# Unit 0's spread in 32 products, unit 2's broadcast earlier, the mixes moved

**Profile.** One profiled execution on the slowest core, in us unless ns is written; L12 is line 12 of the kernel. 1 busy time (PEld: TensorE's weight loads), 2 busy tenths in 40 slices (PEclk: granted clock), 3 DMA queues, 4 the chain that ended last, 5 costly groups with the idle time before them and its releaser, 6 DMA issues.

```text
span 190.0 us, 5764 instructions; the slowest of 8 cores (170.2 to 190.0 us)
## 1 busy us (share of the span) xinstructions
PE 130.1 (68%) x2413; PEld 101.0 (53%) x2413; DVE 116.9 (62%) x333; ACT 87.4 (46%) x216; POOL 76.1 (40%) x71
## 2 busy tenths in 40 slices
PE   0000162877774099798968989979789899869882
PEld 0000141666553077577646858756576777757660
DVE  3999970889917907984815798076559933521221
ACT  2288842825570041582545255437615546427312
POOL 0096045330540735865364388456357430000000
PEclk9999999999999759999999996999999999987996
DMA  5530018010347111512431242245021120010000
GB/s 104 117 137 3 0 17 205 2 25 1 50 117 261 16 38 34 167 46 62 98 119 31 49 163 50 62 20 197 20 58 28 19 60 6 0 44 6 0 3 0
DMA packets 7373, 11.57 MB, mean 61 GB/s; under 512 B 4262, under 2 KB 4566, under 8 KB 7334
## 3 DMA queue, kind: packets, MB, share of 16 engines
q1 hardware_dynamic: 5350, 9.13, 16.2%
q0 software_dynamic: 1984, 1.97, 7.8%
HBM read 9.37 MB, written 0.05 MB: 50 GB/s over the span
## 4 chain that ended last, share of the span: by engine, by line
PE 50%; DVE 23%; issue 10%; DMA 5%; ACT 4%; another core or an unknown queue 4%; SPq 2%; ACTq 0%; DVEq 0%
PE hot_ps L1133 14%; PE pre L1183 13%; PE pool_bank L1203 5%; DVE rows L812 5%; PE turned L1156 5%; PE pre L1193 5%; DVE one_hot L788 4%; DMA hot_ids<-hot_cats 4%; DVE hidden L672 3%; PE pre L1156 2%; DVE hidden L669 2%; SPq L441 2%; ACT hidden L1013 2%; DMA ids_in<-ids 1%
## 5 line engine op out<-in xcount | busy, mean ns | idle before, releaser
L513 POOL DMA_INDIRECT rows<-emb_item,index x59 | 68.0, 1153 | 68.5 <-issue 23.4
L1013 ACT ACTIVATE hidden<-pre,bias_q 128x200 f32<-128x200 f32 x96 | 33.3, 429 | 34.2 <-PE pre L1183 28.0
L1133 PE MATMUL hot_ps<-cat_parts,one_hot 128*128 128x96 bf16 x720 | 39.2, 212 | 9.6 <-issue 5.9
L1133 PEld LDWEIGHTS hot_ps<-cat_parts,one_hot 128*128 128x128 bf16 x720 | 33.9, 101 | 16.2 <-issue 11.4
L1183 PE MATMUL pre<-seq_t,mix 96*32 96x200 f32 x768 | 37.5, 345 | 3.6 <-issue 2.2
L788 DVE TENSOR_SCALAR one_hot<-hot_ids,constants_in 128x512 bf16<-128x512 f16 (+8 forms) x91 | 38.1, 484 | 1.1 <-DMA hot_ids<-hot_cats 1.0
L812 DVE TENSOR_REDUCE rows<-hot_ps 128x160 f32<-128x480 f32 (+2 forms) x48 | 25.9, 566 | 19.6 <-PE hot_ps L1133 18.7
L1183 PEld LDWEIGHTS pre<-seq_t,mix 96*32 96x32 f32 x768 | 25.6, 113 | 13.2 <-issue 3.6
L822 DVE TENSOR_SCALAR logits<-pre,weights_in 128x200 f32<-128x200 f32 x8 | 3.4, 426 | 23.5 <-PE pre L1193 15.9
L1156 PE MATMUL turned<-constants_in,rows 128*128 128x128 f32 x64 | 10.1, 302 | 9.5 <-issue 8.1
L1203 PE MATMUL pool_bank<-rows,spread 128*16 128x96 f32 x400 | 13.2, 262 | 2.4 <-issue 2.1
(11 more groups left out here) (139 smaller groups left out, 147.5 us busy)
## 6 DMA issues: line engine op xcount, KB each, us to landing
hot_ids<-hot_cats SPq DMA_DIRECT2D x7, 800.0 KB, 8.3
seq_t<-seq_t SPq DMA_DIRECT2D x21, 64.0 KB, 3.1
rows<-emb_item,index POOLq DMA_INDIRECT x59
weights_in<-weights SPq DMA_DIRECT2D x1, 716.0 KB, 8.7
cat_f<-cat_table SPq DMA_DIRECT2D x1, 496.0 KB, 5.9
probs<-exps SPq DMA_DIRECT2D x28, 3.1 KB
ids_in<-ids SPq DMA_DIRECT2D x1, 200.0 KB, 2.6
constants_in<-constants SPq DMA_DIRECT2D x1, 187.5 KB, 3.2
```

What stands on the lines that cost most here:

```text
L513: pool.indirect_dma_start(dst, None, table, bass.IndirectOffsetOnAxis(ap=index.bitcast(U32), axis=0)).then_inc(done, 16 * tiles_done)
L1013: ins = nc.scalar.activation(hidden[s][:, r, :], pre[k % PRE_RING][:, j, 0:L], ACT.Relu, bias=bias[:, r:r + 1])
L1133: ins = mm(hot_ps[n % 2][:, i * D:(i + 1) * D], one_hot[half][:, block_at:block_at + P], cat_parts[:, BASES.index(base + j * P)].rearrange ...
```

**Old kernel.**

- median of the timed runs: 194.8 us
- the profiled execution's own time: 191.82 us
- its span, slowest core (core 3): 190.0 us
- spans of cores 0 to 3: 187.0, 189.3, 181.2, 190.0 us
- spans of cores 4 to 7: 170.3, 174.1, 170.2, 175.0 us
- busy: PE, DVE, ACT, POOL: 130.1, 116.9, 87.4, 76.1 us
- DMA moved: 11.57 MB

**Reference program.**

```python
B, L = 1024, 200; N_ITEM, N_CAT, N_USER = 12500, 1000, 12500; D_ID, D_CAT, D_USER = 64, 32, 32   # out of range ids clamp
def attention_pool(seq, tgt, w1, b1, w2, b2):
    t = broadcast_to(tgt[:, None, :], seq.shape)
    h = relu(concatenate([seq, t, seq - t, seq * t], -1) @ w1 + b1)
    return sum(softmax(h @ w2 + b2, axis=1) * seq, axis=1)
user = emb_user[user_id]
cand, exp_seq, ipv_seq = (concatenate([emb_item_id[item], emb_item_cat[cat]], -1) for item, cat in (cand, exp, ipv))
x = concatenate([num_feat1, num_feat2, user, cand, attention_pool(exp_seq, cand, ...), attention_pool(ipv_seq, cand, ...)], 1)
h = relu(bn1(x @ fc1_w + fc1_b)); h = relu(bn2(h @ fc2_w + fc2_b))
return sigmoid(h @ fc3_w + fc3_b - log(1 / score - 1))
```

**Patch.**

- Unit 0's category numbers are spread over half of the tiles at a time (12 or 13 tiles): 32 products of 96 or 104 columns in 8 blocks of at most 512 columns, where there were 112 products in 7 blocks. The one-hots and the warming products wait for their blocks by the new counts.
- SyncE stores the category numbers of units 2 to 7 without a wait, and issues unit 2's broadcast after the first turning block of unit 0 and ahead of the index moves of units 2 to 7. Unit 3's broadcast comes after the moves of unit 1's odd categories.
- The first mix is multiplied on ScalarE in 16 operations; VectorE only adds. The other mixes are multiplied one unit earlier than they were, and added one slot earlier, each right after the second half of the one-hots.
- Pooling gives its quarters to the partitions in another order, ScalarE copies the pooled rows in three operations, with halves swapped, and one product folds them, where there were one copy and three products. One constant is dropped.

```diff
@@ -84,7 +84,7 @@
             end += count
         self.W = end
 
-        self.CONSTANTS = 2 * P + 3 * GB + R + MOST_CHUNKS + 2 * (length // R) + 6
+        self.CONSTANTS = 2 * P + 2 * GB + R + MOST_CHUNKS + 2 * (length // R) + 6
 
 
 def build_program(nc, z):
@@ -111,6 +111,8 @@
     FIRST = 7
     TURNED = T - T // 2
     TURNS = -(-TURNED // TT)
+    SPREADS = [(t0, t1, b, min(b + TT * P // ((t1 - t0) * R), GB))
+               for t0, t1 in ((0, T // 2), (T // 2, T)) for b in range(0, GB, TT * P // ((t1 - t0) * R))]
     ODD_TURNS = -(-(T - TURNED) // TT)
     POINTS = 8
     LATE = range(FIRST - 2, FIRST)
@@ -161,11 +163,10 @@
 
         ident = constants[:, 0:P]
         sel = constants[:, P:P + GB]
-        fold_even = constants[:, P + GB:P + 2 * GB]
+        fold_sel = constants[:, P + GB:P + 2 * GB]
         expand = constants[:, P + 2 * GB:2 * (P + GB)]
         own_r = constants[:, 2 * (P + GB):2 * (P + GB) + R]
         lane_no = constants[:, 2 * (P + GB) + R:2 * (P + GB) + R + MOST_CHUNKS]
-        fold_odd = constants[:, -GB:]
 
         def constant(i, rows, n, after_tiles=0):
             first = 2 * (P + GB) + R + MOST_CHUNKS + i * T + after_tiles
@@ -344,6 +345,7 @@
         gathered = [sem(f"gathered{u}") for u in range(UNITS)]
         misfits_gathered = [sem(f"misfits_gathered{u}") for u in range(UNITS)]
         probs_moved = [sem(f"probs_moved{u}") for u in range(UNITS)]
+        first_mix_scaled = sem("first_mix_scaled")
         first_mix_ready = sem("first_mix_ready")
         mix_scaled = sem("mix_scaled")
         mix_ready = sem("mix_ready")
@@ -476,17 +478,19 @@
             move_index(0, 1, 2, cats_moved)
             move_index(1, 0, 2, index_moved[1])
             load_hot(1)
-            sp.wait_ge(turned_ready, TURNS)
             store_hot(2, UNITS, hot_cats_stored)
+            sp.wait_ge(turned_ready, 1)
+            load_hot(SEQS)
             for u in range(2, UNITS):
                 move_index(u, 0, 2, index_moved[u])
-            load_hot(SEQS)
             for u in range(UNITS):
                 if u > 0:
                     move_odd_cats(u)
+                if u == 1:
+                    load_hot(u + SEQS)
                 if u > 0:
                     move_probs(u - 1)
-                if u + 1 + SEQS < UNITS:
+                if u > 0 and u + 1 + SEQS < UNITS:
                     sp.wait_ge(one_hot_ready, (u + 1) * 2)
                     load_hot(u + 1 + SEQS)
             sp.wait_ge(out_ready, 1)
@@ -862,18 +866,17 @@
                         dst, src = turned_block(u, k)
                         v.tensor_copy(dst, src).then_inc(shared_read, 1)
 
-            def hot_out(u, logits_out, exps_out, late, later, spreads):
+            def hot_out(u, mixes_out, logits_out, exps_out, spreads):
                 one_hot_out(u, 1)
+                mixes_out()
                 logits_out()
                 hot_sum(u, 0)
                 exps_out()
                 hot_sum(u, 1)
-                late()
                 hot_sum(u, 2)
                 if u + 1 < UNITS:
                     one_hot_out(u + 1, 0)
                 spreads()
-                later()
                 for c in range(3, len(CHUNKS[u])):
                     hot_sum(u, c)
 
@@ -881,7 +884,7 @@
                 pass
 
             for c, (half, tiles) in enumerate(CHUNKS[0]):
-                dve.wait_ge(first_hot_ids_ready, max(tiles) // TT + 1)
+                dve.wait_ge(first_hot_ids_ready, sum(t0 <= max(tiles) for t0, _, _, _ in SPREADS))
                 for i, (run, j) in enumerate(strips(tiles)):
                     ins = one_hot_of(0, half, run, j)
                     if c == 0 and i == 1:
@@ -891,24 +894,20 @@
                     hot_sum(0, c - 2)
             for c in range(len(CHUNKS[0]) - 2, len(CHUNKS[0])):
                 hot_sum(0, c)
-            w_prod_0, cand_0, w_seq_0 = mix_operands(0)
-            dve.wait_ge(heads_copied, 1)
+            dve.wait_ge(first_mix_scaled, GB)
             dve.wait_ge(weights_ready, 2)
-            link(v.tensor_tensor(mix[0][:], w_prod_0, cand_0, ALU.mult))
-            v.tensor_tensor(mix[0][:], mix[0][:], w_seq_0, ALU.add).then_inc(first_mix_ready, 1)
+            v.tensor_tensor(mix[0][:], mix[0][:], mix_operands(0)[2], ALU.add).then_inc(first_mix_ready, 1)
             one_hot_out(1, 0)
             for u in range(UNITS - 1):
-                new_group = u % SEQS == SEQS - 1
+                next_mix = mix_add if u % SEQS == SEQS - 1 else mix_out
 
                 def logits_out():
                     if u > 0:
                         score_out(u - 1)
                         max_out(u - 1)
 
-                hot_out(u + 1, logits_out,
+                hot_out(u + 1, (lambda: next_mix(u // SEQS + 1)) if u // SEQS + 1 < NG else nothing, logits_out,
                         (lambda: probs_out(u - 1)) if u > 0 else nothing,
-                        (lambda: mix_out(u // SEQS + 1)) if new_group else nothing,
-                        (lambda: mix_add(u // SEQS + 1)) if new_group else nothing,
                         (lambda: spread_out(u - 1)) if u > 0 else nothing)
                 if u == 0:
                     norm_weights()
@@ -971,13 +970,14 @@
             act.wait_ge(odds_ready, 1)
             nc.scalar.activation(fin[3], fin[2], ACT.Ln).then_inc(log_odds_ready, 1)
 
-            for k in range(TB):
-                n = min(TT, T - k * TT)
+            for k, (t0, t1, b0, b1) in enumerate(SPREADS):
                 act.wait_ge(hot_cats_spread, k + 1)
                 nc.scalar.activation(
-                    hot_ids[0][:, :, k * TT:k * TT + n, :],
-                    spread_ring[k % TURN_RING][:, 0:n * P].rearrange("p (b t r) -> p b t r", b=GB, t=n), ACT.Copy)\
-                    .then_inc(first_hot_ids_ready, 1)
+                    hot_ids[0][:, b0:b1, t0:t1, :],
+                    spread_ring[k % TURN_RING][:, 0:(b1 - b0) * (t1 - t0) * R].rearrange("p (b t r) -> p b t r", b=b1 - b0, r=R),
+                    ACT.Copy).then_inc(first_hot_ids_ready, 1)
+            for b in range(GB):
+                nc.scalar.activation(mix[0][:, b], w1[:, 3], ACT.Copy, scale=cand_t[:, b:b + 1]).then_inc(first_mix_scaled, 1)
             act.wait_ge(last_t_in, 16)
             for s in range(SEQS):
                 nc.scalar.activation(seq_t[s][0:D_ID, TURNED:T, :], last_items(), ACT.Copy).then_inc(rest_filled, 1)
@@ -1025,7 +1025,10 @@
 
             def pool_copy(u):
                 act.wait_ge(pooled_ready, u + 1)
-                nc.scalar.activation(pooled_rows[:], pool_ps, ACT.Copy).then_inc(pooled_copied, 1)
+                half = slice(P // 2, P)
+                nc.scalar.activation(pooled_rows[0:P // 2], pool_ps[0:P // 2], ACT.Copy).then_inc(pooled_copied, 1)
+                nc.scalar.activation(pooled_rows[half, 0:D_ID], pool_ps[half, D_CAT:D], ACT.Copy).then_inc(pooled_copied, 1)
+                nc.scalar.activation(pooled_rows[half, D_ID:D], pool_ps[half, 0:D_CAT], ACT.Copy).then_inc(pooled_copied, 1)
 
             def fold_out(u):
                 act.wait_ge(folded, u + 1)
@@ -1088,13 +1091,13 @@
 
             pe.wait_ge(own_row_ready, 1)
             pe.wait_ge(hot_cats_ready, 1)
-            for k in range(TB):
-                n = min(TT, T - k * TT) * R
+            for k, (t0, t1, b0, b1) in enumerate(SPREADS):
+                n = (t1 - t0) * R
                 if k >= TURN_RING:
                     pe.wait_ge(first_hot_ids_ready, k - TURN_RING + 1)
-                for b in range(GB):
-                    ins = mm(spread_ring[k % TURN_RING][:, b * n:(b + 1) * n], own_row[:, b],
-                             hot_cat[unit_rows(0), k * TT:k * TT + n // R].rearrange("p t r -> p (t r)"), start=True, stop=True)
+                for i, b in enumerate(range(b0, b1)):
+                    ins = mm(spread_ring[k % TURN_RING][:, i * n:(i + 1) * n], own_row[:, b],
+                             hot_cat[unit_rows(0), t0:t1].rearrange("p t r -> p (t r)"), start=True, stop=True)
                 ins.then_inc(hot_cats_spread, 1)
                 if k == TURN_RING - 1:
 
@@ -1105,7 +1108,7 @@
             pe.wait_ge(bias_ready, PIECES)
             pe.wait_ge(pool_cleared, 1)
             pe.wait_ge(cat_part_ready, 3)
-            pe.wait_ge(first_hot_ids_ready, TB - 2)
+            pe.wait_ge(first_hot_ids_ready, TURN_RING + 1)
 
             def keep_warm(bank):
 
@@ -1199,16 +1202,14 @@
                 after(pe, pooled_read, u - 1)
                 pe.wait_ge(spread_ready, u + 1)
                 for at in range(T):
-                    q, t = at % NQ, at // 2 + at % 2 * TURNED
+                    q, t = at // 2 % 2 + at % 2 * 2, at // 2 + at % 2 * TURNED
                     ins = mm(pool_ps[q * Q:q * Q + GB, :], spread[u % SEQS][:, t, :], rows[u][:, at, :],
                              start=(at < NQ), stop=(at + NQ >= T))
                 ins.then_inc(pooled_ready, 1)
 
             def fold(u):
```

(11 more changed lines are left out.)

**After the run.** The edit saved 2.7% of the run time.

The changed kernel took 188.46 us (median of 10 runs), the kernel before 194.04 us (median of 10). The ratio is 0.973, 95% interval 0.967 to 0.979, so about 5.2 us less. Medians are of all runs, while each ratio compares only runs that no slower state of a die had disturbed, so the two need not agree, and the profiled execution of the changed kernel (190.79 us, core 3 at a granted clock of 0.903) was a disturbed one, so the stages behind the turn of unit 0 are also read from a repeat of the same kernel.

What follows compares the result with a forecast made beforehand. TensorE's unit-by-unit sequence was taken to set the kernel's end, the change acting on its waits in the first third. 4 + 2.5 + 1 - 0.3 = 7.2 us, 194.8 to 187.6 us, range 183.0 to 192.5 us.

Steps and rivals of the forecast that it cites:

- The spread stalls TensorE, and fewer products end that: Unit 0's spread: TensorE runs short of instructions; 32 products in place of 112 bring first counts and one-hots about 5 us sooner.
- The stall comes from unit 1's broadcast filling the queues: Unit 0's spread: TensorE's instructions run short while unit 1's broadcast fills the queues; unit counts waited 6.03 us, to 33.63 us.
- The spread is worth 4 us: Unit 0's spread: about 5 us sooner, counted as 4 us because GpSimd still has five gathers and its branch before turning.
- The broadcast is worth 2.5 us: Unit 2's broadcast, issued some 5 us sooner, saves 2.5 us of TensorE's 7.51 us wait before unit 1 is turned.
- The mixes are worth 1 us: Moving 1.74 us mix operations into VectorE's idle places and one to ScalarE gives about 1 us over four groups.
- The folds cost 0.3 us: At the end, three copies and one fold product in place of one and three cost about 0.3 us.
- The way to a slower kernel: Shortage moves to unit 0's one-hot products; unit 3's later broadcast delays one-hots and sums: 196 us; slower by over 0.3%: 0.07.

**Why the prediction was right, and which step was off.**

The time is 2.7% lower (ratio 0.973, interval 0.967 to 0.979; 188.46 us), and 187.6 us had been predicted. The main cause of the gain is the new spread of unit 0 (32 products in place of 112), together with the earlier broadcast of unit 2: the spread alone took the kernel to 0.985 of before (0.973 to 0.996), the order of the broadcasts alone to 0.9925 (0.987 to 0.998), both together to 0.978 (0.968 to 0.988). That the fewer products make the counts earlier is shown; that it is their number, and not the new blocks, that makes the time shorter is not. The expected sum was 7.2 us, and about 5.2 us came.

"The counts" are VectorE's maxima over unit 0 that GpSimd's branch needs, "the longer die" is the one whose cores have the longer spans, and "turned" is the first product that turns a unit's rows.

- **The spread stalls TensorE, and fewer products end that: right for the counts.** They came at about 28 us in place of 33.1 to 34.3 us on every core of the longer die. With the same blocks and copies but 128 products they came at 33.3 to 35.5 us again. That the stall is a shortage of TensorE's instructions was argued, not tested. The traces fit it: the stall sets in right after a packet of 16 KB on an instruction queue (core 3 before: packet between 27 and 28 us, handfuls from 28.41 us on), and with 32 products that packet comes 4 to 5 us later. But no instruction packet runs during the stall, and the other die has the packet without the stall.
- **The stall comes from unit 1's broadcast filling the queues: wrong.** With the 112 products and that broadcast issued only at 35.66 us, after the spread, the counts still came at 33.5 to 34.0 us on all four cores of the longer die, in the same pattern of four or five products and a gap. The kernel was 1.3% slower (196.4 us, interval 0.3% to 2.4%); on one core the first turn waited 3.30 us for gathers beside the late transfer, on the other three it was hardly late. The Trainium skill, in "Runtime: NRT & Kernel Launch", section "Instruction fetch mechanics", says that an engine streams its instructions in blocks through a DMA queue of its own and that this is mostly hidden. If the handfuls are that supply, it is not hidden on the longer die: TensorE gets a few products about every 0.75 us, or 1.5 us, from about 28 us on.
- **The spread is worth 4 us: the term that was mis-sized.** With the old spread put back in the changed kernel the time rose by 1.0% (189.33 against 188.0 us), less than 2 us; the new spread alone took off 1.5%, 2.9 us. In a third comparison, with 32 products cut into 128, the time did not move at all (191.72 against 191.39 us). The prediction expected 5 us, took 1 us off for GpSimd's gathers and let the rest through. In fact most of the 5.5 us were lost on some cores ahead of unit 0's turn: TensorE stood in the middle of unit 0's one-hot products instead (core 3: idle for 5.18 us at 39.80 us, first turn at 45.83 us, before 45.71 us; with the new spread alone, two cores of four turned unit 0 at 44.7 and 47.0 us), and the slowest core counts. Behind such a stop the granted clock was 0.50 (core 3, from 40 to 46 us), which is the 1.2 GHz level; in the trace of before it was 1.00 there. On one more core it fell later: in the repeat of the changed kernel core 0 had waited 2.43 us for ScalarE's copies, in place of 1.10 us, and its 96 hidden-layer products after that took 7.60 us in place of 4.27 us, at a granted clock of 0.50 from 46 to 50 us in place of 1.00. The Trainium skill, in "TensorE: Matmul & The Clock Gate", "Part 1: The HAM clock gate", says that the slow level is the default and that activity releases it; the falls behind the stops fit that rule. The longer wait alone does not explain core 0: in the first trace of the changed kernel core 2 waited 2.50 us at the same place, kept a clock of 1.00 and took 4.27 us.
- **The broadcast is worth 2.5 us: right in kind, nearer to 1.5 us.** The order alone gave 0.75%, 1.5 us. In its trace unit 1 was turned 18.4 us behind unit 0 on the mean of the longer die's four cores, and 20.5 us behind it in the kernel before. GpSimd no longer stood 6.49 us before its branch (2.79 us on core 3 of the changed kernel), and the turn now waits for VectorE's sums.
- **The mixes are worth 1 us: not shown.** With the mixes put back the time rose by 0.7% (188.99 against 188.0 us), with intervals that overlap. In the traces it was clear only on the shorter die, 12.6 in place of 14.2 us in one stage; on the longer die, which makes the time, that stage did not move, and the last unit was turned at 159.1 us with the old mixes and at 159.2 us without them.
- **The folds cost 0.3 us: not tried alone, and no cost is seen.** On core 3 the copies of a unit's pooled rows took 0.65 us in place of 0.25 us and its fold products 0.35 us in place of 0.86 us, which cancels. From the turn of the last unit to the end the four cores of the longer die took 24.4 us on average in the repeat of the changed kernel and 25.8 us before, but also only 24.3 us with the order of the broadcasts alone, where the old folds stand, so that difference is not theirs.
- **The way to a slower kernel happened in part.** Its first half did: a stop of the same kind came in unit 0's one-hot products. Its second half, one-hots of unit 3 waiting for a later broadcast, was small: they waited 1.12 us for it on core 0 of the first trace of the changed kernel and not at all on the longer die of the repeat, where core 1 issued it at 67.22 us and began the one-hots at 72.51 us, straight after its sums. On the shorter die, which does not make the time, one core waited 3.18 us.

What stays open: how much of the time the fewer products themselves are worth. The new spread gave 1.5% on one chip and 1.0% on another, and on a third the kernel with 128 products (191.72 us) was no slower than the whole change beside it (191.39 us, four runs only). Open too is what feeds the handfuls, and why one die of a chip has them in the spread and the other not.

**What to carry to other kernels.**

Where TensorE runs many tiny products and the idle time before each handful is put down to "issue" at an even beat, count instructions, not columns: the same columns in fewer products ended the stall there. Look also where the packets of the instruction queues fall. Then follow the gain to the next stage on every core before it is booked: here the stall moved on, on some cores, to the next dense stretch (unit 0's one-hot products), and TensorE's clock fell behind the stop. When the slowest of eight cores is the time, a gain on the cores that are not the slowest is worth nothing.

**What the runs showed of the hardware that was not expected.**

- The stall in the spread goes with the die that has the longer spans. With 112 products the counts came at 33.1 to 34.3 us on the four cores of one die and at 27.0 to 27.6 us on the other, with the same instructions. Which die it is differs between chips: cores 0 to 3 in the trace of before and in that of the kernels with one part put back, cores 4 to 7 on the two chips of the other experiments. The spans differ in the same way, 188.1 against 172.2 us in the trace of before.
- Within the longer die, too, the stall hits cores differently: with the spread alone, two cores turned unit 0 at 39.8 and 40.8 us and two at 44.7 and 47.0 us.
- The handfuls of the spread set in just behind a packet of 16 KB on an instruction queue: at 28.41 us with a packet between 27 and 28 us (core 3 before). Core 4, on the other die, has the packet too and no handfuls. With 32 products in place of 112 or 128 the packet starts at 31.0 to 34.0 us in place of 26.0 to 28.7 us.
- The clock can take back an early gain: 3.3 of the 4.8 us by which core 0 turned unit 0 sooner went in the next 96 products, which ran at 0.50 for most of their time. It is one core out of the twelve of the longer die in the three traces of the changed kernel.
